# Behind the last output projection: mean product one chunk later, other engines for the ternary tiles and the rounding passes

**Profiler page.** How to read it: one execution, slowest core, us unless ns; L and a number is a source line. 1 busy time by engine, 2 the same in 40 slices (tenths; PEclk the granted TensorE clock), 3 DMA queues, 4 the chain that set the end, 5 groups by cost and what they waited for, 6 DMA issues and landing times.

```text
span 113.0 us, 4783 instructions
## 1 busy us (share of the span) xinstructions
PE 102.0 (90%) x2119; PEld 93.9 (83%) x2119; DVE 57.7 (51%) x148; ACT 41.0 (36%) x119; POOL 20.9 (18%) x33
## 2 busy tenths in 40 slices
PE   5769999999999998999799999999999889929980
PEld 2269999988999997999789999998989889917970
DVE  1481370798514863860029700026997947153941
ACT  5040462522525215222213778621316008552420
POOL 3041027041305900000000142100000333301000
PEclk9999999999999999999999999999999999995898
DMA  3899999899999999999999999989998999400003
GB/s 93 247 404 413 415 391 307 255 278 384 394 312 349 409 404 338 381 378 380 394 383 342 342 378 406 336 323 364 396 371 310 396 354 394 171 6 0 0 6 139
DMA packets 10244, 34.89 MB, mean 309 GB/s; under 512 B 1392, under 2 KB 2032, under 8 KB 10224
## 3 DMA queue, kind: packets, MB, share of 16 engines
q1 hardware_dynamic: 10080, 34.55, 82.6%
q10 hardware_dynamic: 144, 0.04, 0.2%
HBM read 34.18 MB, written 0.39 MB: 306 GB/s over the span
## 4 chain that ended last, share of the span: by engine, by line
DMA 84%; PE 7%; SPq 3%; issue 2%; ACT 1%; DVE 1%; DVEq 0%
DMA slots<-in_w_proj 74%; DMA slots<-in_w_ternary 10%; PE mid L568 4%; PE mid L584 2%; SPq L248 1%; DVE res L795 1%; ACT w_bf L387 1%; PE turn_ps L558 1%; SPq L237 1%; ACT sq L392 0%; SPq L242 0%; SPq L240 0%; DVEq L81 0%; DVE y L767 0%; PE mid L589 0%
## 5 line engine op out<-in xcount | busy, mean ns | idle before, releaser
L422 PE MATMUL proj_ps<-act_t,slots 128*64 128x96 f32 x768 | 34.1, 247 | 0.5 <-issue 0.5
L422 PEld LDWEIGHTS proj_ps<-act_t,slots 128*64 128x64 f32 x768 | 32.4, 137 | 1.3 <-issue 0.8
L422 PE MATMUL proj_ps<-xn_t,slots 128*64 128x96 f32 x512 | 23.4, 248 | 0.7 <-issue 0.7
L422 PEld LDWEIGHTS proj_ps<-xn_t,slots 128*64 128x64 f32 x512 | 21.9, 137 | 1.6 <-issue 1.1
L654 DVE COPY_PREDICATED winner<-att 96x384 f32<-96x384 uint32 x12 | 9.4, 783 | 6.3 <-ACT att L336 5.5
L328 ACT ACTIVATE qk<-proj_ps,small_sb 128x96 f32<-128x96 f32 x16 | 5.5, 341 | 15.5 <-PE proj_ps L422 15.5
L328 ACT ACTIVATE act_t<-proj_ps,small_sb 128x96 f32<-128x96 f32 x16 | 5.5, 341 | 14.4 <-PE proj_ps L422 14.4
L741 DVE TENSOR_REDUCE w_sum<-slots 128x8 f32<-128x1024 f32 x8 | 9.6, 1212 | 1.7 <-DMA slots<-in_w_proj 1.7
L303 POOL TENSOR_TENSOR att<-att,rsm 96x384 f32<-96x384 f32 x4 | 3.3, 824 | 30.9 <-DVE rsm L728 30.9
L284 POOL TENSOR_TENSOR src_hot<-src_is,vote_w 128x576 bf16<-128x576 bf16 x4 | 4.9, 1214 | 20.5 <-DVE src_is L644 20.5
L422 PE MATMUL proj_ps<-x_centred,slots 128*64 128x96 f32 x128 | 7.5, 287 | 1.1 <-DMA slots<-in_w_proj 1.1
(11 more groups left out here) (121 smaller groups left out, 125.8 us busy)
## 6 DMA issues: line engine op xcount, KB each, us to landing
slots<-in_w_proj SPq DMA_DIRECT2D x56, 512.0 KB, 5.8
slots<-in_w_ternary SPq DMA_DIRECT2D x8, 512.0 KB, 5.9
x_t<-in_x_turned SPq DMA_DIRECT2D x2, 192.0 KB, 2.7
out<-res SPq DMA_DIRECT2D x2, 192.0 KB, 1.9
const_sb<-in_const SPq DMA_DIRECT2D x1, 160.5 KB, 5.6
edges_sb<-in_edges SPq DMA_DIRECT2D x1, 36.0 KB, 4.7
small_sb<-in_small ACTq DMA_DIRECT2D x1, 34.5 KB, 2.8
```

Of the source, the lines that this page charges most:

```text
L422: mm = nc.tensor.matmul(bank[c:c + D, :], slots[:, g % SLOTS, k * P + c:k * P + c + D], operand[:, k, :], start=(k == 0), stop=(k == T - 1))
```

**Starting point.**

| | before |
|---|---|
| time, median of 3 (lowest to highest) | 115.0 us (114.84 to 115.55) |
| the profiled execution's own time, its span | 115.15 us, 113.0 us |
| mean granted clock of TensorE | 0.982 |
| busy: PE, DVE, ACT, POOL | 102.0, 57.7, 41.0, 20.9 us |
| HBM read | 34.18 MB, 306 GB/s over the span |
| last variance products end | 103.51 us |
| root (L396) | 103.56, 0.34 us |
| reciprocal (L776) | 103.93, 0.76 us |
| first and last rounding pass on ScalarE (L399) | 105.64 and 107.81, 0.45 and 0.46 us |
| results formed on VectorE (L795), four passes | 109.33 to 110.72 us |

**Task.**

```python
x = x + out @ wo.T + bo                           # x1, 96 x 1024
h = (x - mean(x)) / jnp.sqrt(var(x) + 1e-5)       # layer norm of x1
scale = jnp.maximum(act_scale, 1e-05)
x_int = jnp.clip(jnp.round(h / scale), -127, 127)
w = ternary_weight.astype(jnp.float32) - 1.0      # int32 0, 1, 2 in memory
x = x + (x_int * scale) @ w.T + bias
```

**Change tried.** The mean product of TensorE stands behind chunk WO + 3 instead of WO + 2; chunk WO + 5 gets a free PSUM bank of its own. GpSimd converts ternary tiles 0, 2, 4, 5, 6 and 7, ScalarE tiles 1 and 3, ahead of all squares. GpSimd also multiplies y with 1 / scale for pieces 1 and 2 ahead of time, and with the reciprocal once that is there. The last piece's rounding pass moves from ScalarE to VectorE. The result is formed in two passes of four tiles instead of four of two. Tiles and semaphores that are declared for this are left out below.

```diff
--- before.py
+++ after.py
@@ -68,8 +68,14 @@
 
 WO_BANKS = (3, 0, 2)
 
+MEAN_AFTER = 3
+
 
 PIECES = T // 2
+
+POOL_PIECES = (1, 2)
+
+ACT_TILES = (1, 3)
 
 PRIMED = 8
 
@@ -227,6 +237,8 @@
                 return mid[:, g - 2, 0:N]
             if WO + 2 <= g < WO + 2 + len(WO_BANKS):
                 return mid[:, WO_BANKS[g - WO - 2], 0:N]
+            if g == WO + 5:
+                return turn_ps[:, 1, 0:N]
             return proj_ps[:, g % 2, 0:N]
 
         block = ctx.enter_context(nc.Block())
@@ -250,7 +262,7 @@
                     sp.dma_start(slots[:, g % SLOTS, :].bitcast(I32),
                                  w_ternary[g - PROJ]).then_inc(landed[g % SLOTS], 16)
             for h in range(2):
-                sp.wait_ge(s_fin, 2 * h + 2)
+                sp.wait_ge(s_fin, h + 1)
                 sp.dma_start(out[:, 4 * h:4 * h + 4, :], res[:, 4 * h:4 * h + 4, :]).then_inc(s_out, 16)
             sp.wait_ge(s_out, 32)
 
@@ -304,16 +316,29 @@
                                         rsm[:, heads].unsqueeze(2).to_broadcast([N, HG, N]),
                                         ALU.mult).then_inc(s_att, 1)
 
-            for j in range(0, T, 2):
+            def convert(j):
                 g = PROJ + j
                 pool.wait_ge(landed[g % SLOTS], 16 * (g // SLOTS + 1))
                 nc.gpsimd.tensor_scalar(w_bf[:, j, :], slots[:, g % SLOTS, :].bitcast(I32), -1.0, 1.0, ALU.add,
                                         ALU.mult).then_inc(wbf_pool, 1)
 
+            for j in (0, 2, 4, 5):
+                convert(j)
+            pool.wait_ge(y_ready, 6)
+            nc.gpsimd.tensor_scalar(y_scaled[:].rearrange("p i t n -> p (i t) n"), y[:, 2:6, :], scl[:, 1:2], 1.0, ALU.mult,
+                                    ALU.mult).then_inc(s_y_scaled, 1)
+            for j in (6, 7):
+                convert(j)
+
             std, known = stat[:, 0, :], stat[:, 1, :]
             pool.wait_ge(s_std, 1)
             step(nc.gpsimd.tensor_scalar(known, std, 0.0, QB, ALU.is_ge, ALU.mult))
             nc.gpsimd.tensor_scalar(known, known, ROUND, 1.0, ALU.add, ALU.mult).then_inc(s_bound, 1)
+            pool.wait_ge(s_rstd, 1)
+            pool.wait_ge(s_y_scaled, 1)
+            for i in POOL_PIECES:
+                nc.gpsimd.tensor_tensor(z[:, 2 * i:2 * i + 2, :], y_scaled[:, i - POOL_PIECES[0], :, :],
+                                        stat[:, 2, :].unsqueeze(1).to_broadcast([P, 2, N]), ALU.mult).then_inc(s_z_pool, 1)
 
         @block.scalar
         def _(act):
@@ -387,14 +412,14 @@
                 nc.scalar.activation(w_bf[:, j, :], slots[:, g % SLOTS, :].bitcast(I32), ACT.Copy,
                                      bias=-1.0).then_inc(wbf_act, 1)
 
+            for j in ACT_TILES:
+                convert(j)
             for o in range(T):
                 act.wait_ge(y_ready, o + 1)
                 nc.scalar.activation(sq[:, o, :], y[:, o, :], ACT.Square).then_inc(squares, 1)
-                if 1 <= o <= T // 2:
-                    convert(2 * o - 1)
             act.wait_ge(s_var_ps, 1)
             nc.scalar.activation(stat[:, 0, :], turn_ps[:, 0, 0:N], ACT.Sqrt, bias=warm[:, 0:1]).then_inc(s_std, 1)
-            for i in range(PIECES):
+            for i in range(PIECES - 1):
                 act.wait_ge(s_limit, i + 1)
                 nc.scalar.activation(xi_t[:, 2 * i:2 * i + 2, :], z[:, 2 * i:2 * i + 2, :], ACT.Relu,
                                      bias=lowest[:]).then_inc(s_xi, 1)
@@ -540,12 +565,12 @@
 
             for g in range(WO + 2, PROJ):
                 weights_landed(g)
-                if g >= WO + 2 + len(WO_BANKS):
-                    pe.wait_ge(bank_read, max(2, g - WO - 1))
+                if g >= WO + 6:
+                    pe.wait_ge(bank_read, g - WO - 5)
                 for k in range(T):
                     mm = product(g, k, out_t)
                 mm.then_inc(chunk_done, 1)
-                if g == WO + 2:
+                if g == WO + MEAN_AFTER:
                     pe.wait_ge(s_x_sum, 1)
                     mean_product(all_mean[:, 0:D], x_sum[:], True, False)
                     pe.wait_ge(s_w_mean, 1)
@@ -563,7 +588,10 @@
 
             def prime(first, last):
                 for o in range(first, last):
-                    pe.wait_ge(wbf_act if o % 2 else wbf_pool, o // 2 + 1)
+                    if o in ACT_TILES:
+                        pe.wait_ge(wbf_act, ACT_TILES.index(o) + 1)
+                    else:
+                        pe.wait_ge(wbf_pool, o + 1 - sum(j < o for j in ACT_TILES))
                     for k in range(T):
                         nc.tensor.matmul(sums_to(o), w_bf[:, o, k * P:(k + 1) * P], offset[:],
                                          start=(k == 0 and o % 2 == 0), stop=False, skip_group_check=True)
@@ -583,7 +611,7 @@
                     for o in range(T):
                         nc.tensor.matmul(sums_to(o), w_bf[:, o, k * P:(k + 1) * P], xi_t[:, k, :], start=False, stop=False,
                                          skip_group_check=True)
-            pe.wait_ge(s_xi, PIECES)
+            pe.wait_ge(s_xi_last, 1)
             for o in range(T):
                 for k in (T - 2, T - 1):
                     mm = nc.tensor.matmul(sums_to(o), w_bf[:, o, k * P:(k + 1) * P], xi_t[:, k, :], start=False,
@@ -773,28 +801,44 @@
 
             rstd, bound = stat[:, 2, :], stat[:, 1, :]
             dve.wait_ge(s_std, 1)
-            step(nc.vector.reciprocal(rstd, stat[:, 0, :]))
+            nc.vector.reciprocal(rstd, stat[:, 0, :]).then_inc(s_rstd, 1)
+            dve.wait_ge(s_rstd, 1)
             dve.wait_ge(y_ready, T)
 
             def over_tiles(ap):
                 return ap.unsqueeze(1).to_broadcast([P, 2, N])
 
-            for i in range(PIECES):
+            def multiply(i):
+                nc.vector.scalar_tensor_tensor(out=z[:, 2 * i:2 * i + 2, :], in0=y[:, 2 * i:2 * i + 2, :], scalar=scl[:, 1:2],
+                                               in1=over_tiles(rstd), op0=ALU.mult, op1=ALU.mult).then_inc(s_z, 1)
+
+            def limit(i):
                 tiles = slice(2 * i, 2 * i + 2)
-                nc.vector.scalar_tensor_tensor(out=z[:, tiles, :], in0=y[:, tiles, :], scalar=scl[:, 1:2],
-                                               in1=over_tiles(rstd), op0=ALU.mult, op1=ALU.mult).then_inc(s_z, 1)
-                if i == 0:
-                    dve.wait_ge(s_bound, 1)
-                dve.wait_ge(s_z, i + 1)
-                nc.vector.scalar_tensor_tensor(out=z[:, tiles, :], in0=z[:, tiles, :], scalar=ROUND,
-                                               in1=over_tiles(bound), op0=ALU.add, op1=ALU.min).then_inc(s_limit, 1)
+                return nc.vector.scalar_tensor_tensor(out=z[:, tiles, :], in0=z[:, tiles, :], scalar=ROUND,
+                                                      in1=over_tiles(bound), op0=ALU.add, op1=ALU.min).then_inc(s_limit, 1)
+
+            last = PIECES - 1
+            multiply(0)
+            dve.wait_ge(s_bound, 1)
+            dve.wait_ge(s_z, 1)
+            limit(0)
+            for i in POOL_PIECES:
+                dve.wait_ge(s_z_pool, i)
+                limit(i)
+            multiply(last)
+            dve.wait_ge(s_z, 2)
+            limit(last)
+            dve.wait_ge(s_limit, PIECES)
+            nc.vector.tensor_scalar(xi_t[:, 2 * last:T, :], z[:, 2 * last:T, :], QB - ROUND, 0.0, ALU.add,
+                                    ALU.max).then_inc(s_xi_last, 1)
 
             dve.wait_ge(bank_read, T)
-            for b in range(T // 2):
-                dve.wait_ge(s_ffn, b + 1)
-                nc.vector.scalar_tensor_tensor(out=res[:, 2 * b:2 * b + 2, :],
-                                               in0=mid[:, b, 0:2 * N].rearrange("p (t n) -> p t n", t=2), scalar=scl[:, 4:5],
-                                               in1=base[:, 2 * b:2 * b + 2, :], op0=ALU.mult, op1=ALU.add).then_inc(s_fin, 1)
+            for h in range(2):
+                dve.wait_ge(s_ffn, 2 * h + 2)
+                nc.vector.scalar_tensor_tensor(out=res[:, 4 * h:4 * h + 4, :].rearrange("p (b t) n -> p b (t n)", b=2),
+                                               in0=mid[:, 2 * h:2 * h + 2, 0:2 * N], scalar=scl[:, 4:5],
+                                               in1=base[:, 4 * h:4 * h + 4, :].rearrange("p (b t) n -> p b (t n)", b=2),
+                                               op0=ALU.mult, op1=ALU.add).then_inc(s_fin, 1)
 
 
 def kernel(x, src, dst, edge_type_5, L0_gnn_edge_type_weights, L0_gnn_wq, L0_gnn_bq, L0_gnn_wk, L0_gnn_bk,
```

More of the change, by code:

```diff
@@ L128, in gnn_ffn @@
         z = sb("z", [P, T, N])
+        y_scaled = sb("y_scaled", [P, 2, 2, N])
         xi_t = sb("xi_t", [P, T, N], BF16)
@@ L206, in gnn_ffn @@
         s_rstd = sem("s_rstd")
+        s_y_scaled = sem("s_y_scaled")
+        s_z_pool = sem("s_z_pool")
         s_z = sem("s_z")
@@ L209, in gnn_ffn @@
         s_xi = sem("s_xi")
+        s_xi_last = sem("s_xi_last")
         wbf_pool = sem("wbf_pool")
```

**Predicted.** It took ScalarE's chain, with squares waiting for the last tile's conversion, to set the end. TensorE's end moves from 109.7 to 104.9, 4.8 us, less 0.4 for small waits: 4.4, so 110.6 us, 8 times in 10 between 109.6 and 112.2.

**After the run.** New time over old: 0.959, so faster.

| | before | changed |
|---|---|---|
| time, median (lowest to highest) | 115.28 us of 4 (114.84 to 115.69) | 110.89 us of 4 (109.73 to 111.96) |
| ratio | 1 | 0.959 (0.950 to 0.968) |
| profiled execution: time, span | 115.15, 113.0 us | 111.96, 110.1 us |

The changed kernel is 4.4 us faster. The medians are over all executions; ratios are formed from those that lie close together, so the two can differ by up to 1%. The same kernel moves by 2 to 5 us from one execution to the next (the kernel before from 111.85 to 117.08 us on one chip further down), and the profiled execution of the changed kernel is its slowest. Part of what it lost lies ahead of the change, as these page lines of the changed kernel show (40 equal slices of the span: busy tenths of TensorE and of the DMA engines, granted clock).

What follows compares the result with a forecast made beforehand.

Steps and rivals of the forecast that it cites:

- The sixth square waits for the last landing: ScalarE before the change: converting odd tiles between squares delays the partial sum to 100.20 us, TensorE's variance product to 101.4.
- The stall of 0.90 us ahead of the mean product comes free: TensorE's output products: the fourth output chunk fills the 0.90 us stall, so the products end near 98.3 us.
- TensorE's end moves by 4.8 us: End of TensorE's work: from 109.7 us before to 104.9 after the change, 4.8 us.
- TensorE goes without a gap from the variance products to the end: TensorE runs 0.6 us of variance products and 128 bf16 products at 46 ns each: 5.9 us, from 98.4 to 104.9.
- the first rounded piece: Reciprocal, bound and passes give it near 102.0 us, when priming ends, and the last near 103.6, before it is wanted.
- The 0.4 us that the prediction took back for small waits: Deducted from the 4.8 us by which TensorE's end moves, leaving a gain of 4.4 us in all.
- Adding, storing and ending take 3.3 us as before: After TensorE's last product at 109.7 us, these take the remaining 3.3 us of the span.
- The clock: TensorE before the change: idle 99.3 to 101.4 us, granted clock 0.50 in 103.4 to 105.5, 56 priming products take 3.56 us.
- GpSimd's scaling is worth a tenth or two: Tail: rounded pieces come before they are wanted, so GpSimd's help and merged result passes bring only a tenth or two.
- The estimate for the slower side: Clock 0.50 through priming and products, TensorE ending near 109.3, GpSimd-VectorE contention 1 us or more: about 116.3 us; slower 0.02.

**Why the prediction held, and where it did not.**

The prediction said 110.6 us, a gain of 4.4; measured were 110.89 us against 115.28, a gain of 4.4. On two more chips the changed kernel took 110.13 and 110.16 us, 5.0 and 5.1 less than before, so that the agreement to a tenth is luck; the range and the main cause are not. The main cause is the one it named: the squares that the variance needs stood in ScalarE's queue behind the conversion of the last ternary tile. With nothing but the order of ScalarE's work changed (that conversion after the seventh square instead of the fifth) the time fell to 0.974 (0.971 to 0.977) of before, 112.72 us against 115.12; with nothing but the conversions moved, 112.26 us against 115.25 on the same chip. With the mean product moved alone the ratio was only 0.994.

Point by point:

- The sixth square waits for the last landing: right in the profiled execution before, but only part of the wait. TensorE waited 2.17 us for the partial sum there, and 1.20 us of idle time stood ahead of the last conversion, for its tile. The conversions themselves hold the square back also when the tile is early. With nine idle products put into TensorE's wait and the rest as before, the tile was early, the output products ended at 100.76 and the sum was ready at 101.59: a wait of 0.8 us to be filled. With the mean product moved alone every tile had landed, and TensorE waited 2.29 us.
- How the 2.4 us (by medians) to 3.0 us (by the ratio) measured for the new order divide between the late tile, the conversions themselves and the clock is open. By an estimate from these traces it takes away a wait of 0.8 us where the tile is early and of 2.2 us where it is late, less 0.29 us that TensorE then waits for the last square, and 1.0 us more where the clock falls: 0.5 to 2.9 us in all.
- The stall of 0.90 us ahead of the mean product comes free: right, the changed kernel's trace has none, but the term was too small. The output products end 99.21 - 87.25 = 11.96 us after the last attention product before and 99.96 - 89.22 = 10.74 after, 1.2 us less. With the mean product put back in the changed kernel it is 12.0 us again. In the time it could be measured only roughly: the kernel with conversions and mean product moved was 0.8 us below the one with the conversions alone, in the medians.
- TensorE's end moves by 4.8 us: 4.85, with both traces laid on the last attention product. Two errors of 0.3 to 0.4 us cancel in it: the output products end sooner than the sum had it, and the gap of the next point is inside it.
- TensorE goes without a gap from the variance products to the end: this step failed, by 0.4 to 0.8 us. Laid on the last attention product, the first rounded piece came at 101.98 us in the first trace, as forecast (near 102.0), but the priming products, those of the ternary tiles with a constant, had ended at 101.56. In another execution the piece came 0.4 us later: the chain ran from the landing of the last ternary tile (98.66 us) over its conversion on GpSimd and the rounding bound that stands behind it in GpSimd's queue, and TensorE waited 0.78 us. In two executions, with waits of 0.41 and 0.43 us, the bound was ready in time. There it took 2.51 and 2.53 us from the end of the root to the first piece's product, against 2.24 to 2.31 in six traces of kernels with the old tail (VectorE scales all pieces, ScalarE makes the last rounding pass, four result passes), where TensorE waited 0.2 us or less: GpSimd's scaling made the passes beside it longer, as the last point tells. The 0.4 us that the prediction took back for small waits did not cover this, as the 4.85 us already hold the gap.
- Adding, storing and ending take 3.3 us as before: right within the span (110.1 - 106.84 = 3.26). Outside it the changed kernel takes 0.3 us less (1.75 to 1.90 us against 2.08 to 2.25 with the old tail), which nothing in the sum had.
- The clock: the sum took the fall to 0.50 as belonging to the wait and counted the 1.0 us that it cost the 56 priming products (3.56 against 2.55 us). In the kernel with the mean product moved alone, a wait of 2.3 us was followed by a clock of 1.00. Over 35 executions of the kernel before, 16 had a mean clock of at least 0.994 and a median of 114.8 us, 19 had less than 0.99 and 115.5; the profiled one, with its fall at the end, had 0.982. So at least those 16 went without such a fall, while a low mean does not tell where the fall was. The term belongs to some executions, not to all. The Trainium skill, TensorE: Matmul & The Clock Gate, section "What's actually happening", says that the chip looks at TensorE's activity in a window that runs free of the kernel; the two traces with nearly the same wait and different clocks agree with that. Filling the wait with nine idle products did not settle its price, 115.13 against 115.12 us, since they ended 1.2 us after the sum they were to bridge.
- GpSimd's scaling is worth a tenth or two: wrong within the span. It delays the first piece by 0.2 to 0.3 us, and the other changes of the tail make up for that at best. Its two multiplications run beside VectorE's first limiting passes, which took 0.56 and 0.74 us instead of 0.36. They took 0.70 us each, where half of the 0.82 us that GpSimd takes for a 96x384 multiplication would be 0.41, by estimate. With the tail put back, the stretch from the end of the output products to the end of the span was 10.2 and 10.3 us, with the new one 10.1, 10.2 and 10.6, the last where the bound stood behind the late conversion. The Trainium skill, SBUF — State Buffer, section "Who interferes with whom", says that a VectorE instruction with two inputs in SBUF contends with a GpSimd instruction that reads SBUF; the limiting pass has two such inputs, and 0.36 against 0.74 us agrees.

The estimate for the slower side (clock at 0.50 throughout) did not come: the clock was 1.00 from 99 to 105 us in the changed kernel's trace, and the contention over the scaling cost 0.2 to 0.3 us, not 1. Its sum is also high: TensorE's end at 109.3 instead of 109.7 and 1 us of contention make 115.7 us, and 116.3 needs some 1.6 us of contention.

**What to carry to other kernels.**

The engines took their queues in order in all these traces, so look at what stands in front of the instruction that the critical chain needs, also when the data for it are early: reordering alone gave 2.4 us by the medians and 3.0 by the ratio here, without moving work to another engine. Only the conversion that stood last mattered; three others stayed between the squares at no cost to TensorE. When the work is moved, look at the new engine's queue in the same way; here the rounding bound ended up behind the last conversion. Where executions of one kernel differ by 2 us, lay the traces on a common event just ahead of the change and compare distances from there; the spans of one pair alone would have said 2.9 us for a change of 4.4. Such an event fixes only its own engine: with the old order the last tile landed 11.7 us after it in one execution and at most 9.5 in another, and TensorE's wait for the sum was 2.2 us in the first and would have been 0.8 in the second.

**What the runs showed of the hardware.**

- A wait of 2.2 us of TensorE in one execution and of 2.3 us in another was followed by a granted clock of 0.50 in the first and of 1.00 in the second.
- Time less span depends on the end of the kernel: 1.75 to 1.90 us with the new tail (21 executions), 2.08 to 2.27 with the old one (35 of the kernel before and 9 of the changed one with the tail put back). Which part of the tail does it was not tried.
- In the changed kernel's traces, beside GpSimd's 128x192 multiplications a 128x192 pass of VectorE takes 0.56 to 0.74 us that takes 0.36 alone. That GpSimd's are slowed too (0.59 to 0.71 us each) is an estimate, from half of the 0.82 us of its 96x384 multiplications.
